# First attention of a two-layer decoder: scores as three f16 products of split halves instead of one f32 product, one unit at a time

### Which function is being tuned?

```python
q = (x @ wq.T + bq).reshape(B, S, 16, 64).transpose(0, 2, 1, 3)
k, v = ...                                     # the same with wk, wv
q, k = _rope(q, k)                             # x * cos + rotate(x) * sin
scores = jnp.einsum('bhqd,bhkd->bhqk', q, k)
scores = jnp.where(causal[None, None], -jnp.inf, scores)
attn = jax.nn.softmax(scores / math.sqrt(64), axis=-1)
out = jnp.einsum('bhqk,bhkd->bhqd', attn, v)
out = out.transpose(0, 2, 1, 3).reshape(B, S, 1024) @ wo.T + bo
x = _layernorm(x + out)
```

### What does the change do?

q and k are kept as pairs of f16 tiles, high and low, instead of one f32 tile. GpSimd's sum goes to a ring of three f32 buffers (`qk_sum`); ScalarE casts it to f16 (`qkh`), and VectorE subtracts that from the sum (`qkl`). A head's scores become three f16 products, low·high, high·low and high·high, added in PSUM. Scores are made for one unit in every slot, instead of two units in every second slot, so the two halves of the partitions no longer alternate from product to product. The units of a quad go through all four sequences for one group of heads before the next group. The scores have two PSUM banks instead of three and the turned probabilities two instead of one. In TensorE's slot the turn of the probabilities stands before the piece of v, and the attended product before the projected piece in all slots; on ScalarE the copy of v goes last, behind the new cast.

```diff
@@ -1126,8 +1126,8 @@
     NF, NV = NQUAD * PIECES, NQUAD * 2 * QUAD
     AHEAD = 14
     NAT = 6
-    NSC = 3
     NR = 3
+    NQS = 3
     NXO = 4
     NST = 3
 
@@ -1159,7 +1159,9 @@
         xout = many("xout", NXO, [P, 1, D])
         xh, xl = many("xh", 2, [P, QUAD * S], F16), many("xl", 2, [P, QUAD * S], F16)
         straight, crossed, swapped = (many(a, NR, [P, QUAD * S]) for a in ("straight", "crossed", "swapped"))
-        qk = [many(a, 2, [P, HC, QUAD * S]) for a in "qk"]
+        qk_sum = many("qk_sum", NQS, [P, QUAD * S])
+        qkh = [many(f"{a}h", 2, [P, HC, QUAD * S], F16) for a in "qk"]
+        qkl = [many(f"{a}l", 2, [P, HC, QUAD * S], F16) for a in "qk"]
         v = many("v", 2, [P, QUAD, H * 64])
         negmax, total, recip = (many(a, 2, [P, HU]) for a in ("negmax", "total", "recip"))
         p, pn, pt = many("p", 2, [P, HU, P]), many("pn", 2, [P, HU, P]), many("pt", 2, [P, HU * P])
@@ -1173,8 +1175,8 @@
 
         def ps(name):
             return ctx.enter_context(nc.psum_tensor(f"{tag}_{name}", [P, 512], F32))
-        scp = [ps(f"scores{i}") for i in range(NSC)]
-        ptp = ps("turned")
+        scp = [ps("scores0"), ps("scores1")]
+        ptp = [ps("turned0"), ps("turned1")]
         prj = [ps("proj0"), ps("proj1")]
         avp, msc = ps("attended"), ps("misc")
 
@@ -1185,6 +1187,7 @@
         s_xin = [sem(f"x_in{i}") for i in range(2)]
         s_xT, s_xhi, s_xlo, s_res = sem("x_turned"), sem("x_high"), sem("x_low"), sem("residual")
         s_prj, s_sin, s_rot, s_qk = sem("proj_ps"), sem("crossed"), sem("rotated"), sem("qk_sum")
+        s_qh, s_ql = sem("qk_high"), sem("qk_low")
         s_swap = [sem(f"swapped{i}") for i in range(NR)]
         s_vp, s_v = sem("v_ps"), sem("v_done")
         s_S, s_max, s_exp, s_rec, s_norm = (sem("scores_ps"), sem("max_done"), sem("exp_done"),
@@ -1215,7 +1218,7 @@
 
         def unit(u):
 
-            return u // 16, u // 2 % 4, 2 * (u // 8 % 2) + u % 2
+            return u // 16, u % 4, u // 4 % 4
 
         def v_at(t):
             i, rest = divmod(t + AHEAD, 2)
@@ -1309,25 +1312,25 @@
                 n, b, g = unit(u)
                 if u == 0:
                     pe.wait_ge(s_c[2], 16 * 4)
-                if b == 0:
-                    pe.wait_ge(s_qk, PIECES * n + 4 * g + 8)
-                wait(pe, s_exp, u + 2 - NSC)
-                out = [scp[(u + i) % NSC] for i in range(2)]
-                at = slice(b * S, (b + 1) * S)
-                for i in range(2):
-                    nc.tensor.matmul(out[i][:], identb[:], causal[:], start=True, stop=False, skip_group_check=True)
+                if b == 0 and g % 2 == 0:
+                    pe.wait_ge(s_ql, PIECES * n + 4 * g + 8)
+                wait(pe, s_exp, u - 1)
+                out = scp[u % 2]
+                nc.tensor.matmul(out[:], identb[:], causal[:], start=True, stop=False, skip_group_check=True)
                 for j in range(HU):
-                    for i in range(2):
-                        r, c = place(g + i, j)
-                        mm = nc.tensor.matmul(out[i][:, j * P:(j + 1) * P], qk[0][n % 2][r, c, at], qk[1][n % 2][r, c, at],
-                                              start=False, stop=True, skip_group_check=True)
-                mm.then_inc(s_S, 2)
+                    r, c = place(g, j)
+                    o, at = out[:, j * P:(j + 1) * P], slice(b * S, (b + 1) * S)
+                    qh, ql, kh, kl = (t[n % 2][r, c, at] for t in (qkh[0], qkl[0], qkh[1], qkl[1]))
+                    nc.tensor.matmul(o, ql, kh, start=False, stop=False, skip_group_check=True)
+                    nc.tensor.matmul(o, qh, kl, start=False, stop=False, skip_group_check=True)
+                    mm = nc.tensor.matmul(o, qh, kh, start=False, stop=True, skip_group_check=True)
+                mm.then_inc(s_S, 1)
 
             def turn_p(u):
                 pe.wait_ge(s_norm, u + 1)
-                wait(pe, s_PT, u)
+                wait(pe, s_PT, u - 1)
                 for j in range(HU):
-                    mm = nc.tensor.transpose(ptp[:, j * P:(j + 1) * P], pn[u % 2][:, j, :], ident[:])
+                    mm = nc.tensor.transpose(ptp[u % 2][:, j * P:(j + 1) * P], pn[u % 2][:, j, :], ident[:])
                 mm.then_inc(s_T, 1)
 
             def piece(f):
@@ -1364,7 +1367,7 @@
                 mm.then_inc(s_AV, 1)
 
             def out(row, t):
-                pe.wait_ge(s_att, 16 * (row // 4) + 2 * (row % 4) + 10)
+                pe.wait_ge(s_att, 16 * (row // 4) + 12 + row % 4 + 1)
                 wait(pe, s_xlo, turns_to(t))
                 wait(pe, s_v, vs_to(t))
                 wait(pe, s_y, row)
@@ -1377,19 +1380,16 @@
                 n, f, i, row = quad_at(t), t + AHEAD, v_at(t), row_at(t, 0)
                 if n is not None:
                     turn_x(n, t)
-                if t % 2 == 0:
-                    if 0 <= t + 2 < NU:
-                        scores(t + 2)
-                    if 0 <= t - 1 < NU:
-                        attend(t - 1)
+                if 0 <= t + 2 < NU:
+                    scores(t + 2)
+                if 0 <= t - 1 < NU:
+                    attend(t - 1)
                 if 0 <= f < NF:
                     piece(f)
-                if t % 2 and 0 <= t - 1 < NU:
-                    attend(t - 1)
+                if 0 <= t < NU:
+                    turn_p(t)
                 if i is not None:
                     values(i, t)
-                if 0 <= t < NU:
-                    turn_p(t)
                 if t == -AHEAD + 1:
 
                     pe.wait_ge(s_vb, 1)
@@ -1418,21 +1418,27 @@
             def turned(u):
                 act.wait_ge(s_T, u + 1)
                 wait(act, s_AV, u - 1)
-                nc.scalar.copy(pt[u % 2][:], ptp[:]).then_inc(s_PT, 1)
+                nc.scalar.copy(pt[u % 2][:], ptp[u % 2][:]).then_inc(s_PT, 1)
 
             def exps(u):
                 i = u % 2
                 act.wait_ge(s_max, u + 1)
                 wait(act, s_norm, u - 1)
                 for j in range(HU):
-                    ins = nc.scalar.activation(p[i][:, j, :], scp[u % NSC][:, j * P:(j + 1) * P], ACT.Exp, scale=1.0,
+                    ins = nc.scalar.activation(p[i][:, j, :], scp[i][:, j * P:(j + 1) * P], ACT.Exp, scale=1.0,
                                                bias=negmax[i][:, j:j + 1], accum_out=total[i][:, j:j + 1])
                 ins.then_inc(s_exp, 1)
+
+            def qk_high(f):
+                n, c, a = f // PIECES, f % PIECES // 2, f % 2
+                act.wait_ge(s_qk, f + 1)
+                wait(act, s_S, 16 * (n - 2) + (8 if c < 4 else 16))
+                nc.scalar.copy(qkh[a][n % 2][:, c, :], qk_sum[f % NQS][:]).then_inc(s_qh, 1)
 
             def values(i):
                 n, half, b = i // 8, i // 4 % 2, i % 4
                 act.wait_ge(s_vp, i + 1)
-                wait(act, s_AV, 16 * (n - 2) + 8 * half + 2 * b + 2)
+                wait(act, s_AV, 16 * (n - 2) + 8 * half + 4 + b + 1)
                 nc.scalar.copy(v[n % 2][:, b, half * 512:half * 512 + 512], msc[:]).then_inc(s_v, 1)
 
             def attended(u):
@@ -1456,12 +1462,14 @@
                     high(n)
                 if 0 <= t - 1 < NU:
                     attended(t - 1)
-                if i is not None:
-                    values(i)
                 if 0 <= t < NU:
                     turned(t)
                 if 0 <= t + 2 < NU:
                     exps(t + 2)
+                if 0 <= t + AHEAD - 2 < NF:
+                    qk_high(t + AHEAD - 2)
+                if i is not None:
+                    values(i)
 
         @block.gpsimd
         def _(pool):
@@ -1476,8 +1484,8 @@
                 n, c, a, i = f // PIECES, f % PIECES // 2, f % 2, f % NR
                 pool.wait_ge(s_swap[i], 32 * (f // NR + 1))
                 pool.wait_ge(s_rot, f + 1)
-                wait(pool, s_S, 16 * (n - 2) + (8 if c < 4 else 16))
-                nc.gpsimd.tensor_tensor(qk[a][n % 2][:, c, :], straight[i][:], swapped[i][:], ALU.add).then_inc(s_qk, 1)
+                wait(pool, s_ql, f - NQS + 1)
+                nc.gpsimd.tensor_tensor(qk_sum[f % NQS][:], straight[i][:], swapped[i][:], ALU.add).then_inc(s_qk, 1)
 
             def residual(n):
                 pool.wait_ge(s_xin[n % 2], 16 * (n // 2 + 1))
@@ -1529,7 +1537,7 @@
                 i = u % 2
                 dve.wait_ge(s_S, u + 1)
                 wait(dve, s_exp, u - 1)
-                nc.vector.tensor_reduce(negmax[i][:], scp[u % NSC][:].rearrange("p (h t) -> p h t", h=HU), AX.X, ALU.max,
+                nc.vector.tensor_reduce(negmax[i][:], scp[i][:].rearrange("p (h t) -> p h t", h=HU), AX.X, ALU.max,
                                         negate=True).then_inc(s_max, 1)
 
             def rotate(f):
@@ -1541,6 +1549,12 @@
                                                in1=tables[a][1][:], op0=ALU.add, op1=ALU.mult).then_inc(s_sin, 1)
```

(8 more changed lines are left out.)

### What did one profiled run look like?

The page is one execution under the profiler, slowest core; times in us unless marked ns, Lnnn a source line. Parts: engine busy times, 40 slices in busy tenths (PEclk is TensorE's granted clock), DMA queues, the critical chain, the costliest instruction groups (busy, mean ns, idle before and its releaser), DMA issues. The chain is left out here.

```text
span 1435.5 us, 37195 instructions
## 1 busy us (share of the span) xinstructions
PE 1169.2 (81%) x12411; PEld 847.1 (59%) x12411; DVE 1008.5 (70%) x2437; ACT 917.6 (64%) x2592; POOL 884.5 (62%) x995
## 2 busy tenths in 40 slices
PE   5999999999999689989887459982648999984780
PEld 2566666666666546666555349982526767663680
DVE  5666667676665368898998647762958898994564
ACT  2777767676777467767664259972636878763433
POOL 3777777676776446668778727773543445565364
PEclk9999999999999889999999679995969999997795
DMA  5444434443221132222211113345132222110524
GB/s 184 164 165 152 162 145 169 156 158 122 81 78 44 48 88 60 77 61 80 58 46 33 48 51 89 86 115 124 38 92 74 56 72 71 50 33 17 163 69 117
DMA packets 157037, 132.60 MB, mean 92 GB/s; under 512 B 61414, under 2 KB 114965, under 8 KB 156851
## 3 DMA queue, kind: packets, MB, share of 16 engines
q1 hardware_dynamic: 148852, 116.19, 26.1%
q0 software_dynamic: 6656, 11.94, 2.6%
q10 hardware_dynamic: 1344, 2.10, 0.6%
HBM read 45.52 MB, written 44.45 MB: 63 GB/s over the span
## 5 line engine op out<-in xcount | busy, mean ns | idle before, releaser
L1472 POOL TENSOR_TENSOR own_pn<-own_p,own_recip 128x512 f32<-128x512 f32 x128 | 133.1, 1040 | 106.5 <-DVE own_recip L1526 106.0
L1428 ACT ACTIVATE own_p<-own_scores,own_negmax 128x128 f32<-128x128 f32 x512 | 182.4, 375 | 6.3 <-DVE own_negmax L1532 0.8
L879 DVE TENSOR_REDUCE cross_negmax<-cross_scores 128x4 f32<-128x512 f32 x256 | 173.8, 681 | 15.1 <-PE cross_scores L516 13.7
L771 POOL TENSOR_TENSOR cross_less<-cross_addmask,cross_negmax 128x512 bf16<-128x512 bf16 x128 | 137.3, 1082 | 74.2 <-DVE cross_negmax L879 48.8
L644 ACT ACTIVATE cross_pt<-cross_scoresT 128x512 f32<-128x512 f32 x256 | 151.6, 595 | 41.4 <-PE cross_scoresT L529 40.4
L528 PE MATMUL cross_scoresT<-cross_identb,cross_less 128*128 128x128 bf16 x1024 | 144.2, 221 | 6.2 <-POOL cross_less L771 5.0
L774 POOL CAST cross_less<-cross_negmax 128x512 bf16<-128x512 f32 x128 | 82.0, 645 | 108.7 <-DVE cross_negmax L879 107.5
L529 PE MATMUL cross_scoresT<-cross_q,cross_kblock 128*128 128x128 f16 x1024 | 144.1, 221 | 0.0
L638 ACT ACTIVATE cross_high<-cross_proj,cross_low_bias,cross_low_rows 128x512 f16<-128x512 f32 x120 | 93.1, 777 | 65.4 <-PE cross_proj L421 64.4
L1880 POOL DMA_INDIRECT results<-mix0x_yo,mix0x_xg x80 | 94.0, 1175 | 41.6 <-issue 23.8
L528 PEld LDWEIGHTS cross_scoresT<-cross_identb,cross_less 128*128 128x128 bf16 x1024 | 102.0, 100 | 27.9 <-POOL cross_less L771 8.3
(11 more groups left out here) (363 smaller groups left out, 3824.8 us busy)
## 6 DMA issues: line engine op xcount, KB each, us to landing
own_swapped<-own_crossed SPq DMA_DIRECT2D x256, 128.0 KB, 2.0
slots<-own_unused SPq DMA_DIRECT2D x76, 260.0 KB, 2.3
cross_kblock<-cross_krows SPq DMA_DIRECT2D x256, 32.0 KB, 1.9
cross_wstage<-in_mix_w SPq DMA_DIRECT2D x32, 256.0 KB, 3.1
mix0x_xg<-slots SPq DMA_DIRECT2D x40, 130.0 KB, 2.3
cross_cin<-in_ctx SPq DMA_DIRECT2D x16, 256.0 KB, 2.9
cross_xin<-after SPq DMA_DIRECT2D x16, 256.0 KB, 3.7
mix1x_stage<-in_mix_w SPq DMA_DIRECT2D x16, 256.0 KB, 4.0
```

The costliest lines, as they stand in the source:

```text
L771: ins = nc.gpsimd.tensor_tensor(less[u % NB][:], addmask[n % 2][:, b, :].unsqueeze(1).to_broadcast([P, HU, P]), shift, ALU.add)
L879: nc.vector.tensor_reduce(negmax[u % NB][:], scp[u % 2][:].rearrange("p (h t) -> p h t", h=HU), AX.X, ALU.max, negate=True).then_inc(s_max, 1)
L1428: ins = nc.scalar.activation(p[i][:, j, :], scp[u % NSC][:, j * P:(j + 1) * P], ACT.Exp, scale=1.0, bias=negmax[i][:, j:j + 1], accum_out= ...
L1472: nc.gpsimd.tensor_tensor(pn[i][:], p[i][:], recip[i][:].unsqueeze(2).to_broadcast([P, HU, P]), ALU.mult)\
```

### How long did it take before?

| | us |
|---|---|
| median of 3 runs (lowest, highest) | 1438.88 (1437.36, 1441.42) |
| the profiled execution, its time | 1437.36 |
| the profiled execution, its span | 1435.5 |

### What was predicted before the run?

TensorE was taken to bound the first attention: 15 us more for scores against 18 to 36 us of waits gone, net 3 to 21 us less, put at 5 less for jitter: 1434 us, range 1418 to 1460.

### What happened to the run time?

New time over old: 1.0069, so slower.

The changed kernel took 1448.69 us (median of 5 runs, 1446.78 to 1453.35) against 1438.88 us before: 9.8 us slower, ratio 1.0069, 95% interval 1.0049 to 1.0091.

What follows compares the result with a forecast made beforehand.

Steps and rivals of the forecast that it cites:

- TensorE sets the pace: First attention, 100 to 440 us: TensorE busy 326.51 of 340.00 us, the other engines 230.85 to 245.78; 3.54 us a unit.
- TensorE's waits for the copy of the turned probabilities would go: Attended product in odd slots, waiting for ScalarE's copy: nearly all gone, 0.14 to 0.28 us a unit, 18 to 36 us.
- The scores would cost TensorE 0.12 us more a unit: Scores on TensorE: twelve f16 products, 0.66 us a unit, against 0.545 in f32; 15 us over 128 units.
- The engines other than TensorE have room: First attention: ScalarE at 3.1 us and VectorE at 3.2 us a unit stay under TensorE's 3.4 to 3.5, not by much.
- The size of the added work: Per unit: ScalarE gains one cast, 0.55 us; VectorE one subtraction of 0.69 to 0.94 us, taken as 0.8.
- The way to slower that the forecast named: VectorE's subtraction at 0.94 us and ScalarE's waits push the unit to 3.65 us, kernel 1453 us; chance of slower 0.35.

### Why was the prediction wrong?

The forecast was 5 us less; the kernel became 9.8 us slower. The range, 1418 to 1460 us, held the time; the direction was wrong. In the order of its steps:

**TensorE sets the pace: right for the steady part of the changed kernel.** TensorE was 98.5% busy there. With f32 products in the same new schedule, 0.31 us more work a unit for TensorE made the unit 0.25 us longer (3.67 to 3.93), although VectorE and ScalarE had less to do. Downwards the room was small: with two of three products left out, 0.45 us less work made the unit only 0.13 us shorter, and VectorE was then 96% busy.

**TensorE's waits for the copy of the turned probabilities would go: right.** The 26.9 us that the attended product waited for ScalarE's copy between 100 and 440 us are gone. The unit grew by 0.07 us while TensorE's scores grew by 0.27, so about 0.20 us a unit came back, within the 0.14 to 0.28 that was forecast. It shows in TensorE's own starts: 0.11 us a unit less at the projected pieces, 0.09 at the turn of the probabilities. (The forecast took a unit as 3.54 us; it was 3.60.)

**The scores would cost TensorE 0.12 us more a unit: this step failed, it was 0.27.** The price of one f16 product, 0.055 us, was right, and so was the reading that the f32 passes of two row halves had run side by side. Left out was the step between products of 128 rows (causal, attended) and products of 64 rows (scores). It costs 0.10 us on the way in and 0.09 us on the way out, and the new schedule takes both steps in every unit instead of once for two units. The forecast set 0.66 us, twelve bare products, against 0.545 us, a measured stretch that held the step back. From the first product of scores to the attended product the twelve took 0.77 us, 0.11 more than forecast, and the step in front of them, now in every unit, is another 0.05. From the causal product to the attended one it is 1.08 us a unit after, 0.81 before. The Trainium skill, page "TensorEngine Tiling (Array Packing)", section "Key Properties", states that changing the tiling mode drains TensorE and that different tiles load and multiply independently; the traces here agree with both: 0.10 us at the change, and 24 f16 products in alternating halves in 0.78 us against 12 in one half in 0.77. The net of the steady part was 0.27 less 0.20, 0.07 us a unit, 7 us over units 16 to 112, where a gain was forecast.

**The engines other than TensorE have room: this step failed at the start of the stage.** The forecast compared their busy time with TensorE's in the steady part only. Ahead of the first scores VectorE has no gap: a piece of q or k takes it 1.92 us, 0.59 of it the new subtraction. From VectorE's third piece to the first scores it was 17.4 us instead of 13.5; in the kernel with the subtraction left out it was 13.6. The first scores came 4.0 us later. TensorE waited meanwhile, and as its scores began its granted clock fell to 0.50 for 10 us, so that unit 16 was 6.0 us late. With the subtraction left out unit 16 came 4.2 us earlier, the clock stayed at 1.00, and the kernel took 1444.33 us, 4.4 us less. In the steady part the same removal was worth only 0.035 us a unit.

**The size of the added work: a little more than went into the sum.** The subtraction was 0.94 us on average between 100 and 440 us (1.005 and 0.866), where 0.8 was taken, and brought VectorE to 90%. ScalarE's cast was 0.64 us, where 0.55 was taken.

**The way to slower that the forecast named** was a unit of 3.65 us and 1453 us, from VectorE's subtraction at 0.94 us and ScalarE's waits. Its numbers came close (3.67 us, 1448.69 us), its reason is not what made the steady part longer: with the subtraction left out the unit was still 3.64 us. That the numbers met is luck.

**The main cause.** In the changed kernel the loss has two parts of nearly the same size. Of the 13.0 us by which unit 112 is late in the profiled execution, 6.0 are there by unit 16: VectorE's subtraction, which takes 3.9 us in the fill, and 2.0 us in the units behind it, where TensorE's clock was at half. The other 7.0 are TensorE's: the scores of one unit in one row half, with a step between 128 and 64 rows in every unit, take it 0.27 us more, and only 0.20 come back from its waits.

Behind both stands that, against the kernel before, the split does not earn its own work. Added to the kernel before, with TensorE's work unchanged, the cast and the subtraction for each of 128 pieces cost 12.6 us (1453.86 against 1441.23). Putting the f16 products to use in pairs, where TensorE needs 0.65 us a unit for scores instead of 0.81, brought that to 1448.80, still 7.6 us over the kernel before. The new schedule with one unit at a time, which removes TensorE's waits and gives up the row halves side by side, came to 1448.69: by the ratios to the kernel before, 1.0069 against 1.0056 with intervals that overlap, no better and no worse. Without the split the new schedule alone cost 35.6 us over before (1476.21 against 1440.59), so there the f16 products do pay, but only for what the schedule itself had lost.

**What stays open.** The cast on ScalarE was not taken away by itself. In the fill it costs nothing that shows (13.6 us from the third piece to the first scores with it, 13.5 in the kernel before); its share in the steady part is not known. Why the clock fell in the changed kernel is not shown to be TensorE's waiting alone: with the split in pairs under the old schedule TensorE was less busy from 35 to 40 us (2.29 us against 2.92), and its clock stayed at 1.00. With the pairs the clock was at half five times for 3.4 us in the steady part, so some of what they should have gained went there; how much was not measured. What stops the kernel with one product of three, VectorE at 96% or ScalarE's copies, was not separated.

### What carries over to other kernels?

Price a change of number format by all that makes the new format: here three cheap products needed a cast and a subtraction for each piece, and the engine that was 68% busy in the steady part had no gap at all ahead of the first scores once the subtraction was there. Read the fill of a pipeline as a stage of its own, with its own bound, before the steady part is summed, and compare two fills from an event that both have (here VectorE's third piece), as the profiled executions differ by up to 2.6 us ahead of it. When products of 64 rows stand between products of 128, count the switches as well as the products, and keep both row halves in use: regrouping from two units to one doubled the switches and took the second half away.

### What did the runs show of the hardware?

- Products of 64 rows in alternating row halves and PSUM banks run side by side in f16 too: a pair every 0.055 us, against one every 0.055 us in one half (24 in 0.78 us, 12 in 0.77). In f32, 16 alternating passes and 8 in one half both take 1.09 us to the next kind of product.
- A step from a product of 128 rows to one of 64 costs 0.10 us, and 0.09 us back, at a granted clock of 1.00.
- VectorE's subtraction of two SBUF tiles of 128 x 512 waits for a GpSimd addition that is already running. In the kernel after it took 0.68 us where GpSimd had nothing of size to do. When it began inside an addition, it ended about 0.55 us behind the addition's end, however early it had begun: 0.80 us with 0.25 us of overlap, 1.06 with 0.52 (an addition from 211.89 to 213.16 us, the subtraction from 212.64 to 213.70), 1.77 with 1.22. In the start of the stage, where VectorE has no gap, it is the other way round: the addition began inside a subtraction, which kept its 0.68 us, and took 1.63 to 1.68 us instead of 1.27. The timeline of both:

```profile
206.09 0.68 DVE L1556 TENSOR_TENSOR own_kl<-own_qk_sum,own_kh 128x512 f16<-128x512 f32 x1
...
212.64 1.06 DVE L1556 TENSOR_TENSOR own_kl<-own_qk_sum,own_kh 128x512 f16<-128x512 f32 x1
```

```profile
32.29 1.68 POOL L1488 TENSOR_TENSOR own_qk_sum<-own_straight,own_swapped 128x512 f32<-128x512 f32 x1 [0.23 <-DVE own_straight L1550]
...
211.89 1.27 POOL L1488 TENSOR_TENSOR own_qk_sum<-own_straight,own_swapped 128x512 f32<-128x512 f32 x1
```
